# Shared-key attention: in two of its four slots TensorE takes the weighing of values ahead of the scores

## What was changed

In slots 0 and 3 TensorE still makes scores first and weighs second; in slots 1 and 2 it weighs first. The four transposes of `gs`, which stood after the slot-2 weighing, now stand first in slot 2. The lists of the other engines, the semaphores and the products themselves are as they were.

```diff
-                if c < CK - 1:
-                    if core:
-                        scores(s - 1, q, c + 1, s)
-                elif live(s, B):
-                    scores(s, p, 0, s + 1)
-                if c < 2 and tail:
-                    weigh(c + 2, s - 1)
-                if c >= 2 and core:
-                    weigh(c - 2, s)
+                if c == 2 and tail:
+                    pe.wait_ge(s_["gc"], s - 1)
+                    need(pe, s_["t"], s - 2)
+                    for j in range(2):
+                        for i in range(2):
+                            last = nc.tensor.transpose(OUT[:, (2 * j + i) * P:(2 * j + i + 1) * P], gs[:, i, j, :], ident)
+                    last.then_inc(s_["gt"], 1)
+                for kind in ("scores", "weigh") if c in (0, 3) else ("weigh", "scores"):
+                    if kind == "scores":
+                        if c < CK - 1:
+                            if core:
+                                scores(s - 1, q, c + 1, s)
+                        elif live(s, B):
+                            scores(s, p, 0, s + 1)
+                    elif c < 2:
+                        if tail:
+                            weigh(c + 2, s - 1)
+                    elif core:
+                        weigh(c - 2, s)
                 if c in (1, 3) and live(s, B):
                     project_q(s, p, c // 2, s + 1)
...
-                if c == 2 and tail:
-                    pe.wait_ge(s_["gc"], s - 1)
-                    need(pe, s_["t"], s - 2)
-                    for j in range(2):
-                        for i in range(2):
-                            last = nc.tensor.transpose(OUT[:, (2 * j + i) * P:(2 * j + i + 1) * P], gs[:, i, j, :], ident)
-                    last.then_inc(s_["gt"], 1)
```

## The computation

```python
B, S, C = (8, 256, 64)   # the launch calls it with B = 16, S = 256 tokens
H, KD = (8, 64)
q = jnp.einsum('bsc,oc->bso', x, Wq).reshape(b, s, H, KD).transpose(0, 2, 1, 3)
k = jnp.einsum('bsc,oc->bos', x, Wk)
v_conv = jnp.einsum('bsc,oc->bos', x, Wv)
v = v_conv.reshape(b, s, KD)
scores = jnp.einsum('bhsd,bdt->bhst', q, k) * scale
attn = jax.nn.softmax(scores, axis=-1)
ctx = jnp.einsum('bhst,btd->bhsd', attn, v)
ctx = ctx.transpose(0, 2, 1, 3).reshape(b, H * KD, s)
out = jnp.einsum('bcp,oc->bop', ctx, Wo)
```

## Baseline

| | |
|---|---|
| time, median of 3 runs | 782.97 us (780.78 to 787.08) |
| the profiled execution, its span | 785.61 us, 783.8 us |
| TensorE (PE) busy in the span | 715.6 us, 91% |
| ScalarE, VectorE, GpSimd busy | 501.6, 482.9, 211.9 us |
| stage of the change | about 160 to 355 us of the span |
| PE busy and granted clock, 190 to 230 us | 39.79 of 40.00 us, 1.00 |
| the same, 250 to 290 us | 40.00 of 40.00 us, 1.00 |
| ScalarE and VectorE busy, 250 to 290 us | 33.00 and 29.56 us |
| PE's idle time before its product at 148.19 us | 1.89 us, waiting for GpSimd's `l_xd` |
| granted clock, 145 to 150 us, 150 to 155 us | 0.74, 0.50 |
| PE's idle times at 346.64 and 350.94 us | 1.37 and 1.56 us, waiting for GpSimd's `l_wz` |

### Profiler output for the unedited kernel

How to read it: one execution, slowest core, us unless ns; L and a number is a source line. 1 busy time by engine, 2 the same in 40 slices (tenths; PEclk the granted TensorE clock), 3 DMA queues, 4 the chain that set the end, 5 groups by cost and what they waited for, 6 DMA issues and landing times.

```text
span 783.8 us, 14107 instructions
## 1 busy us (share of the span) xinstructions
PE 715.6 (91%) x4100; PEld 446.7 (57%) x4100; DVE 482.9 (62%) x1517; ACT 501.6 (64%) x1276; POOL 211.9 (27%) x381
## 2 busy tenths in 40 slices
PE   2799689889999999987999999977897999999997
PEld 1377579765666666654444555435787545454443
DVE  4589568647777777774555555444797255555542
ACT  1477347647888888874666666653675366666664
POOL 0147630014344444451111111014341011111100
PEclk9899769769999999999999999997898799999999
DMA  8600000000000000000000000000000000000000
GB/s 210 160 2 1 0 1 2 0 1 1 2 0 0 0 0 0 0 2 1 0 1 1 0 0 0 2 1 0 2 0 1 1 8 7 8 7 0 8 7 14
DMA packets 3397, 8.84 MB, mean 11 GB/s; under 512 B 404, under 2 KB 2840, under 8 KB 2968
## 3 DMA queue, kind: packets, MB, share of 16 engines
q1 hardware_dynamic: 3352, 8.29, 4.0%
HBM read 7.24 MB, written 1.05 MB: 11 GB/s over the span
## 4 chain that ended last, share of the span: by engine, by line
PE 78%; DVE 9%; issue 4%; POOL 3%; DMA 3%; ACT 3%; SPq 1%; POOLq 0%; DVEq 0%; ACTq 0%
PE psum L1416 17%; PE psum L1405 10%; PE psum L1105 8%; PE psum L1406 8%; PE psum L1118 7%; PE psum L923 3%; DMA w_raw<-weights 3%; PE psum L1400 2%; PE psum L875 2%; PE psum L1424 2%; PE psum L1092 2%; PE psum L883 1%; DVE sa_sm L973 1%; PE psum L1377 1%; PE psum L890 1%
## 5 line engine op out<-in xcount | busy, mean ns | idle before, releaser
L1485 ACT ACTIVATE ff_h<-psum,par 128x512 f32<-128x512 f32 x256 | 174.4, 688 | 119.7 <-PE psum L1406 118.1
L1416 PE MATMUL psum<-ff_h,par 128*64 128x512 f32 x512 | 139.6, 624 | 0.1
L1192 ACT ACTIVATE l_pr<-psum,l_nm 128x256 f32<-128x256 f32 x256 | 118.4, 481 | 18.2 <-DVE l_nm L1224 18.1
L1405 PE MATMUL psum<-ff_xh,w_hl 128*128 128x512 f32 x256 | 115.9, 453 | 1.8 <-DVE T L1003 1.2
L1406 PE MATMUL psum<-ff_xl,w_hl 128*128 128x512 f32 x256 | 102.5, 400 | 0.0
L1582 DVE TENSOR_TENSOR ff_part<-psum,ff_yb 128x512 f32<-128x512 f32 x48 | 33.2, 692 | 97.3 <-ACT ff_yb L1475 96.9
L1405 PEld LDWEIGHTS psum<-ff_xh,w_hl 128*128 128x128 f32 x256 | 49.2, 192 | 75.3 <-ACT ff_h L1485 67.1
L1221 DVE TENSOR_REDUCE l_sm<-psum 128x4 f32<-128x1024 f32 x64 | 78.1, 1220 | 20.4 <-PE psum L1105 19.4
L1118 PE MATMUL psum<-l_pr,l_wz 128*64 128x256 f32 x512 | 70.0, 395 | 7.4 <-POOL l_wz L1283 7.4
L1105 PE MATMUL psum<-l_kk,l_qq 64*128 64x256 f32 x512 | 75.1, 413 | 1.6 <-ACT l_pr L1192 1.6
L1642 POOL TENSOR_TENSOR ff_ex<-euler,ff_dm 128x4 f32<-128x4 f32 x16 | 16.1, 1008 | 206.8 <-DVE ff_dm L1513 206.8
(11 more groups left out here) (219 smaller groups left out, 1378.7 us busy)
## 6 DMA issues: line engine op xcount, KB each, us to landing
w_raw<-weights SPq DMA_DIRECT2D x2, 1508.0 KB, 17.4
par<-small SPq DMA_DIRECT2D x1, 1213.5 KB, 23.1
xf<-x_feat SPq DMA_DIRECT2D x8, 128.0 KB, 2.9
T<-x_tok SPq DMA_DIRECT2D x1, 1024.0 KB, 7.4
out<-T SPq DMA_DIRECT2D x8, 128.0 KB, 1.9
con<-consts SPq DMA_DIRECT2D x1, 292.0 KB, 20.8
con<-consts SPq DMA_DIRECT2D x1, 207.5 KB
w_raw<-weights SPq DMA_DIRECT2D x2, 96.0 KB
```

The lines of the kernel that those rows point to most:

```text
L1192: last = nc.scalar.activation(pr[c][:, u, :], unit(c % 2, u), ACT.Exp, bias=nm[c][:, u:u + 1], scale=SCALE, accum_out=z[c][:, u:u + 1])
L1405: nc.tensor.matmul(HP[i % 2], w, xh[p][:, :], start=True, stop=False)
L1416: nc.tensor.matmul(Y[g % 2][u * C:(u + 1) * C, :], w2[:, b * C:(b + 1) * C], f["h"][(2 * m + u) % 4][:, :], start=(m % HB == 0), stop=(m % ...
L1485: nc.scalar.activation(f["h"][j % 4][:, :], HP[j % 2], ACT.Gelu, bias=b1[:, block_of(j):block_of(j) + 1]).then_inc(s_["gelu"], 1)
```

## Expected

The prediction took TensorE to bound the stage at 11.6 us a step. Waits of 1.1 + 1.8 less 0.6 us saved, about 32 us over 13 full steps, plus 2 at the ends: 783 + 34 = 817 us, range 807 to 843.

## On the chip

The kernel now needs 6.6% more time.

The changed kernel takes 835.22 us (median of 4 runs, 833.47 to 840.52) against 785.03 us of the kernel before (780.78 to 787.09): a ratio of 1.0662, 95% interval 1.0614 to 1.071. The time lies in the forecast range of 807 to 843 us, 18 us above the likeliest case of 817 us.

What follows compares the result with a forecast made beforehand.

Steps and rivals of the forecast that it cites:

- likeliest case of 817 us: Whole kernel: 783 us plus 34 us for the changed stage; slower by over 1% was given a chance of 0.93.
- Two new waits of 1.1 and 1.8 us a step: TensorE's steady step: 1.1 us waiting for VectorE's copies of `gs`, 1.8 us for the next image's `xd`.
- The `gs` transposes as what runs into the first wait: Slot 2: moved-up transposes follow slot-1 scores by 1.15 us, VectorE's copies end 2.2 us after them; TensorE waits 1.1 us.
- A saving of 0.6 us a step from three changes of shape fewer: TensorE's step: 10 changes of shape instead of 13, each costing 0.2 us, save 0.6 us.
- 2.3 to 2.5 was forecast: TensorE's steady step: added waits of 1.1 and 1.8 us less 0.6 us saved, about 32 us over 13 full steps.
- The clock as what lies above: TensorE's clock may fall above 817 us: 0.50 after 1.89 us idle, not lowered after 1.37 and 1.56 us.
- Some 2 us at the ends: Ends of the changed stage, outside the 13 full steps: some 2 us added to the time.

## Review

### Why the prediction was right in direction and short in size

The main cause is the order of VectorE's list against the new order of TensorE's: the time rose by 50.2 us, and moving two pieces of VectorE's work took all of it back. In the changed kernel TensorE waits in every steady step (one image, 11.70 us before the change) about 1.2 us for VectorE's copies of the weighed sums `gs`, which stand behind the maximum of the slot-1 scores, and about 1.7 us for the normalised next image `xd`, which stands behind the maximum of the slot-2 scores. With TensorE's new order kept and VectorE's copies and normalisation moved ahead of those two maxima, the kernel took 783.67 us, against 835.22 us without the moves and 782.86 us before the change (ratio 1.0002, interval 0.9975 to 1.0029). With the copies moved alone it took 811.11 us, with the normalisation alone 809.02 us: each wait is a cost of its own.

- **Two new waits of 1.1 and 1.8 us a step: right.** The trace shows 14.0 and 20.6 us in twelve steps, 1.17 and 1.72 us each.
- **The `gs` transposes as what runs into the first wait: half of the mechanism.** The prediction said that TensorE would wait because these transposes were moved up. They are what stands in the wait, but with them put back behind the slot-2 products and the rest of the change kept, TensorE still waited 14.7 us in twelve steps, now in front of the slot-2 weighing, which starts a new sum in the bank that the copies read. The prediction overlooked that this weighing, moved up too, has to wait for the copies as well: weighing first is enough for the wait. Both products wait for the same copies, so the size came out the same; that the sum did not suffer is luck.
- **A saving of 0.6 us a step from three changes of shape fewer: too large.** A step of the changed kernel in which the clock did not fall took 14.37 us on average against 11.70, +2.67 where 2.3 to 2.5 was forecast. With both pieces of VectorE's work moved ahead, where TensorE has no waits, a step took 11.50 us: the new order is worth 0.2 us a step, 2.5 us in twelve, and the end of the stage took 2.5 us longer, so the time did not move. From one start to the next in TensorE's timelines, 16 weighings in a row take 1.88 us where two runs of eight took 2.02, 16 scores in a row take 1.92 (in the changed kernel) where two runs of eight took 2.14, and the projections with the transposes of `gs` right behind them 1.59 where they took 1.74 apart. So the three changes that went are worth 0.5 us, a little less than counted, and most of that turns into delay. With both pieces moved the 16 scores took 2.26 us, 0.34 more: the last exponential that reads the bank of the second eight runs from 246.63 to 247.11 us, the step after it on ScalarE ends at 247.20, and the weights of the second eight load from 247.31. That this exponential is the delay fits the times, and was not tried. In the changed kernel the step less its two waits (1.17 and 1.72 us) is 11.48 us, again 0.2 us below before; in part this is that the last projection ahead of the wait for `gs` takes 0.28 us to its end, where the next product would have started after 0.12. That a change of shape costs something is also in the chain of the kernel before, 0.32 against 0.12 us for the first and the next product of the query projection. The Trainium skill states in TensorEngine Tiling (Array Packing), Key Properties, that changing the tiling mode drains the engine; the longer first product agrees with it.
- **The clock as what lies above: right that it falls, open what it costs.** In the profiled execution the clock fell from 1.00 to 0.50 after the wait for `xd` in 4 of 12 steps, and those took 16.0 us instead of 14.3 to 14.6. With the wait filled by 11 extra products in each step the clock stayed at 1.00 and the twelve steps were 6.5 us shorter. So the twelve steps add up: 178.96 us less the 138.00 us with VectorE's work moved ahead is 41.0 us, of which 34.6 are waits and 6.5 the clock. Yet the median with the wait filled, 835.77 us, is no better than 835.22 us, and the profiled execution of the changed kernel, 840.52 us, is the slowest of its four, so the share of the clock in the median stays open. The Trainium skill describes such falls in TensorE: Matmul & The Clock Gate, "HAM oscillation — how this bites in real kernels", where waits of some 3 to 5 us for a DMA between bursts of products throttle the engine again. The trace shows falls behind shorter waits, and not behind each: the waits for `xd` at the start of the twelve steps are 1.54 to 2.01 us long, the clock fell after 4 of them, two of 1.66 us among these, and after the other 8, of 1.54 to 1.77 us, it stayed at 1.00.
- **Some 2 us at the ends: the term that was mis-sized.** From the last `xd` transpose to the first product of the next layer's experts the changed kernel took 48.56 us, the kernel before 36.99: 11.6 us more. The windows view of that stretch (TensorE's busy time, count, granted clock), before and after:

```profile
332.47:369.46 36.99, 28.82 (x212) 0.95 0.00 1
374.89:423.45 48.56, 35.80 (x211) 0.79 0.00 1
```

TensorE's idle times there add up to 8.2 us before and 12.8 us after, 4.6 us more, of which two waits for `gs` of 1.04 and 2.19 us are the greater part. The other 7.0 us are busy time of the same products at a lower clock: between 351 and 356 us of the kernel before TensorE ran at 1.00, in the same part of the changed kernel, 402 to 410 us, behind the wait of 2.19 us, at 0.59. The four kernels that kept the full wait for `gs` took 47 to 50 us here, the one with both pieces of VectorE's work moved 39.5 us. The prediction gave no working for its 2 us.

Together: 12 x 2.67 = 32.0 us of waits less saving, 6.5 us of clock and 11.6 us at the end (4.6 of waits, 7.0 of clock) are 50.1 us of the profiled execution's 54.9; most of the rest, 4.3 us, lies ahead of the stage, where both kernels have the same instructions and the start of the stage varied from 146.3 to 153.7 us among the eight profiles.

### What to carry to other kernels

A new order on the engine that sets the pace is half a change: for every product that moves up, look on the other engines' lists for what makes its operand, and for what still reads the buffer that it overwrites, and see what stands ahead of those there. Here two moves on VectorE, which was idle for a quarter of the twelve steps before the change, gave back all that the reorder had cost. When a loop gains waits, size its last passes by themselves: here they cost 11.6 us where 2 were forecast.

### What the runs showed that was not expected

Weighing first in slot 1 alone was expected to gain a little and took 795.41 us, 1.0093 to 1.0166 of the time before. The new waits are only 0.16 us a step for `gs` and 0.25 us for `xd`. The slot-1 scores come 0.9 us later in the step and the copies of `gs` with them; late copies on VectorE push back its next maximum, and that pushes back `xd`.

The clock did not go by idle time summed over a step. With the transposes of `gs` put back behind the slot-2 products, TensorE waited 1.2 us for `gs` and 0.75 to 1.22 us for `xd` in each step, and it stayed at 1.00. With the copies of `gs` moved ahead on VectorE there was one wait of 1.3 to 1.7 us for `xd` and none for `gs`, less idle time in all, and it fell in three of twelve steps; with the normalisation moved ahead, and 1.2 us for `gs` alone, in none. Each count is from one profiled execution.
